# Laying out the transposed weight parts by a copy inside SBUF for one bias product of 512 columns

## The edit

The blocks are reordered to high again, high, low, whole, and ScalarE copies only the first 96 rows to cT, right after the copy of the whole block and no longer at the end of the iteration. A new DMA on SyncE's queue, issued ahead of the second read of c_bc, moves cT from 96 rows of 128 to c_lines, 24 rows (part, expert) of 512 (tile, token); the other rows of c_lines are zero. The bias is one product of 512 columns, with one mb2 of 128 columns instead of four; it waits for that DMA. At the start, three loads of bias rows replace twelve, and mb2_sb and its parts are a quarter as wide; GpSimd clears c_lines in addition.

```diff
--- before.py
+++ after.py
@@ -69,8 +69,9 @@
     DEPTH = 4
     PAIR = 2
     PARTS = 4
-    HIGH, LOW, AGAIN, WHOLE = range(PARTS)
+    AGAIN, HIGH, LOW, WHOLE = range(PARTS)
     PART = E * T
+    LINES = (PARTS - 1) * E
     assert PARTS * PART == P
 
     x_rows = x.rearrange("g (c p) d -> p (g c) d", p=P)
@@ -115,8 +116,8 @@
         w2_lo = sb("w2_lo", [P, E, D], F32R)
         mb1_sb = sb("mb1_sb", [E, D])
         mb1T = sb("mb1T", [P, E])
-        mb2_sb = sb("mb2_sb", [P, T, D])
-        mb2 = sb("mb2_parts", [P, T, D], F32R)
+        mb2_sb = sb("mb2_sb", [P, D])
+        mb2 = sb("mb2_parts", [P, D], F32R)
 
 
         x_sb = sb("x_sb", [P, 2, T, D])
@@ -152,7 +153,8 @@
         first_e = sb("first_e", [P, T, E])
         tilt = sb("tilt", [P, T, E])
         c_parts = sb("c_parts", [P, PARTS, E, T])
-        cT = sb("cT", [P, P], F32R)
+        cT = sb("cT", [WHOLE * PART, P], F32R)
+        c_lines = sb("c_lines", [P, TOK], F32R)
         c_whole = sb("c_whole", [P, P])
         c_row = nc.dram_tensor("c_row", (1, E * TOK), F32, kind="Internal").ap()
         c_bc = sb("c_bc", [P, 2, E, TOK])
@@ -246,6 +248,8 @@
         c_whole_ready = sem("c_whole_ready")
         cT_ready = sem("cT_ready")
         c_flat = sem("c_flat")
+        lines_in = sem("lines_in")
+        bias_done = sem("bias_done")
         cb_in = [sem(f"cb_in{q}") for q in range(E // PAIR)]
         h_ps = sem("h_ps")
         g_ready = sem("g_ready")
@@ -258,7 +262,7 @@
         o_ready = sem("o_ready")
         o_stored = sem("o_stored")
 
-        CLEARED, CONSTS, DIAG, SETUPS, ROUTE_STEPS = 8, 9, 11, 7, 6
+        CLEARED, CONSTS, DIAG, SETUPS, ROUTE_STEPS = 8, 10, 12, 7, 6
 
         block = ctx.enter_context(nc.Block())
 
@@ -342,6 +346,17 @@
                 columns = slice(q * PAIR * TOK, (q + 1) * PAIR * TOK)
                 sp.dma_start(c_bc[:, i.parity, q * PAIR:(q + 1) * PAIR, :].rearrange("p e t -> p (e t)"),
                              c_row[0, columns].partition_broadcast(P)).then_inc(cb_in[q], 16)
+
+            def write_lines(i):
+
+                if absent(i):
+                    return
+                sp.wait_ge(cT_ready, i.count(1, 1))
+                if i.k is None and i.c == 0:
+                    sp.wait_ge(pool_const, CONSTS)
+
+                after(sp, bias_done, i.count(1, 0))
+                sp.dma_start(c_lines[0:LINES, :].bitcast(F32), cT[:].bitcast(F32)).then_inc(lines_in, 16)
 
             def store(m, out_view):
                 if absent(m):
@@ -359,9 +374,8 @@
             sp.dma_start(W2_sb[:], W2.rearrange("(j p) d -> p j d", p=P)).then_inc(W2_landed, 16)
             sp.dma_start(w2_sb[:], w2.rearrange("e f d -> f e d")).then_inc(w2_landed, 16)
             sp.wait_ge(pool_const, CLEARED)
-            for part in (HIGH, LOW, AGAIN):
-                for t in range(T):
-                    sp.dma_start(mb2_sb[part * PART + t:(part + 1) * PART:T, t, :], mb2_rows).then_inc(b2_rows, 16)
+            for part in (AGAIN, HIGH, LOW):
+                sp.dma_start(mb2_sb[part * E:(part + 1) * E, :], mb2_rows).then_inc(b2_rows, 16)
 
             third = first.at(2)
             load(third, rows(third, x_rows), rows(third, adj_rows))
@@ -379,6 +393,7 @@
                         sp.lower_val(s.count(16, 16))
                         for q in range(E // PAIR):
                             sp.lower_val(s.count(E, PAIR * (q + 1) - 2 * E))
+                write_lines(b)
                 read_rows(b, 1)
                 read_rows(b, 2)
                 if not opened(f, 3):
@@ -468,7 +483,7 @@
                 step(n, 4, nc.gpsimd.tensor_tensor(c_parts[:, WHOLE].rearrange("p e t -> p t e"), tilt[:], chosen[:],
                                                    ALU.mult))
                 whole = c_parts[:, WHOLE].rearrange("p e t -> p (e t)")
-                both = c_parts[:, HIGH:AGAIN + 1:2].rearrange("p r e t -> p r (e t)")
+                both = c_parts[:, AGAIN:HIGH + 1].rearrange("p r e t -> p r (e t)")
                 step(n, 5, nc.gpsimd.tensor_tensor(both.bitcast(F32R), whole.unsqueeze(1).to_broadcast([P, 2, PART]),
                                                    one[:].unsqueeze(2).to_broadcast([P, 2, PART]), ALU.mult))
                 nc.gpsimd.tensor_tensor(c_parts[:, LOW].rearrange("p e t -> p (e t)"), whole,
@@ -487,6 +502,7 @@
             const(nc.gpsimd.memset(mb2_sb[:], 0.0))
             assert const.n == CLEARED
             const(nc.gpsimd.memset(lg[:], LOWEST))
+            const(nc.gpsimd.memset(c_lines[:].bitcast(F32), 0.0))
             assert const.n == CONSTS
             pool.wait_ge(eps_landed, 16)
             const(nc.gpsimd.tensor_scalar(eps1[:], eps1[:], 1.0, None, ALU.add))
@@ -587,8 +603,8 @@
                     return
                 act.wait_ge(cT_ps, n.count(1, 1))
 
-                after(act, down_done, n.count(E, 2 - E))
-                nc.scalar.activation(cT[:], bankO[:, 0:P], ACT.Copy).then_inc(cT_ready, 1)
+                after(act, lines_in, n.count(16, 0))
+                nc.scalar.activation(cT[:], bankO[0:WHOLE * PART, 0:P], ACT.Copy).then_inc(cT_ready, 1)
 
             def gelu(i, e):
                 if absent(i):
@@ -671,6 +687,7 @@
                 high(b, 3)
                 high(b, 4)
                 c_whole_copy(i)
+                cT_copy(i)
                 gelu(i, 2)
                 gelu(i, 3)
                 high(b, 5)
@@ -679,7 +696,6 @@
                 gelu(i, 4)
                 normalise(f)
                 gelu(i, 5)
-                cT_copy(i)
 
             run(act, iteration)
 
@@ -880,9 +896,9 @@
             logits(first)
             top_two(first)
             choose(first)
-            dve.wait_ge(b2_rows, 16 * 3 * T)
+            dve.wait_ge(b2_rows, 16 * 3)
             nc.vector.tensor_copy(mb2[:], mb2_sb[:]).then_inc(mb2_split, 1)
-            low_rows = slice(AGAIN * PART, (AGAIN + 1) * PART)
+            low_rows = slice(AGAIN * E, (AGAIN + 1) * E)
             dve.wait_ge(mb2_split, 1)
             nc.vector.tensor_tensor(mb2[low_rows], mb2_sb[low_rows], mb2[low_rows].bitcast(F32),
                                     ALU.subtract).then_inc(mb2_split, 1)
@@ -1049,11 +1065,10 @@
 
                 if absent(i):
                     return
-                pe.wait_ge(cT_ready, i.count(1, 1))
+                pe.wait_ge(lines_in, i.count(16, 16))
                 if i.k is None and i.c == 0:
                     pe.wait_ge(mb2_split, 2)
-                for t in range(T):
-                    mm(bankY[:, t * P:(t + 1) * P], mb2[:, t, :], cT[:], False, False)
+                mm(bankY[:], mb2[:], c_lines[:], False, False).then_inc(bias_done, 1)
 
             def output_transposes(m):
                 if absent(m):
```

## The computation

```python
x = x + gnn(layernorm(x), adj)          # ((1+eps) x + adj x) @ W1 + b1, relu, @ W2 + b2
tokens = layernorm(x)
logits = tokens @ router_w.T
rw, re = top_k(softmax(logits), 2);  rw = rw / rw.sum(-1)
combine = zeros((N, 8)); combine[arange(N)[:, None], re] = rw
out = tokens
for e in range(8):
    h = gelu(tokens @ w1[e] + b1[e])
    out = out + combine[:, e:e+1] * (h @ w2[e] + b2[e])     # b2[e]: the expert bias
x = x + out
```

## Baseline

| | |
|---|---|
| median of 3 runs | 355.48 us |
| the profiled execution's own time, its span | 357.44 us, 355.6 us |
| TensorE (PE) busy | 327.0 us, 92% |
| VectorE (DVE) busy | 296.0 us, 83% |
| ScalarE (ACT) busy | 246.2 us, 69% |
| GpSimd (POOL) busy | 190.1 us, 53% |
| mean granted TensorE clock | 0.964 |
| DMA, mean | 147 GB/s |
| TensorE's waits from 60 to 335 us | 3.4 us once for the weights from GpSimd, 1.5 us in four for z from VectorE |
| copy to cT on ScalarE | 16 times, median 0.262 us |
| reads of c_bc | 64 of 512 KB, median 5.9 us from issue to landing |
| write of c_row, 16 KB | 16 times, 1.4 us from issue to landing |

### Its profile

The page is one execution under the profiler, slowest core; times in us unless marked ns, Lnnn a source line. Parts: engine busy times, 40 slices in busy tenths (PEclk is TensorE's granted clock), DMA queues, the critical chain, the costliest instruction groups (busy, mean ns, idle before and its releaser), DMA issues.

```text
span 355.6 us, 6774 instructions
## 1 busy us (share of the span) xinstructions
PE 327.0 (92%) x1715; PEld 272.7 (77%) x1715; DVE 296.0 (83%) x961; ACT 246.2 (69%) x480; POOL 190.1 (53%) x285
## 2 busy tenths in 40 slices
PE   0859879999999999999999999999999999998785
PEld 0738668887888878888878888888888788886653
DVE  2546778979997999989898989999998989999483
ACT  1263747878685977879686869687797868676471
POOL 4433726375763838284665748384737567324300
PEclk9995969999999999999999999999999999999699
DMA  6520370918254462818162654628191726152541
GB/s 189 148 89 3 78 248 6 307 48 269 89 163 168 135 224 64 293 31 293 60 231 95 179 177 137 219 78 277 31 301 56 257 85 219 41 183 86 145 147 32
DMA packets 38363, 52.30 MB, mean 147 GB/s; under 512 B 2386, under 2 KB 30148, under 8 KB 38340
## 3 DMA queue, kind: packets, MB, share of 16 engines
q1 hardware_dynamic: 38016, 51.83, 45.6%
q10 hardware_dynamic: 324, 0.21, 0.3%
HBM read 47.57 MB, written 4.46 MB: 146 GB/s over the span
## 4 chain that ended last, share of the span: by engine, by line
PE 39%; POOL 22%; issue 16%; DVE 9%; DMA 8%; ACT 3%; SPq 1%; POOLq 0%; DVEq 0%; ACTq 0%
PE bankY L931 11%; PE bankH L931 9%; DMA adj_sb<-in_adj 8%; PE bankB L931 8%; PE bankA L931 7%; POOL rs L429 4%; POOL adj_sb L297 3%; POOL rs L411 3%; POOL xb L420 3%; DVE gc L825 2%; POOL c_parts L474 2%; POOL ve L427 2%; PE bankT L945 2%; PE bankA L988 2%; DVE z L767 1%
## 5 line engine op out<-in xcount | busy, mean ns | idle before, releaser
L833 DVE TENSOR_TENSOR gc_lo<-gc,gc_hi 128x512 fp32r<-128x512 f32 x128 | 86.4, 689 | 19.3 <-ACT gc_hi L609 19.2
L599 ACT ACTIVATE g_sb<-bankH,mb1T 128x512 f32<-128x512 f32 x128 | 87.2, 682 | 16.8 <-PE bankH L931 15.4
L825 DVE TENSOR_TENSOR gc<-g_sb,c_bc 128x512 f32<-128x512 f32 x128 | 88.4, 704 | 2.7 <-DMA c_bc<-c_row 2.7
L609 ACT ACTIVATE gc_hi<-gc 128x512 fp32r<-128x512 f32 x128 | 75.3, 625 | 3.3 <-DVE gc L825 2.4
L297 POOL TENSOR_TENSOR adj_sb<-adj_sb,diag 128x256 f32<-128x256 f32 x30 | 25.4, 867 | 82.8 <-DMA adj_sb<-in_adj 79.8
L931 PE MATMUL bankH<-zT_hi,w_lo 128*128 128x512 f32 x128 | 57.6, 450 | 0.4 <-ACT g_sb L599 0.4
L931 PE MATMUL bankY<-gc_hi,w_lo 128*128 128x512 f32 x128 | 52.8, 413 | 1.9 <-DVE gc_lo L833 1.0
L931 PE MATMUL bankH<-zT_lo,w_hi 128*128 128x512 f32 x128 | 51.4, 401 | 0.0
L931 PE MATMUL bankH<-zT_hi,w_hi 128*128 128x512 f32 x128 | 51.1, 400 | 0.0
L931 PE MATMUL bankY<-gc_lo,w_hi 128*128 128x512 f32 x128 | 50.9, 398 | 0.0
L931 PE MATMUL bankY<-gc_hi,w_hi 128*128 128x512 f32 x128 | 50.8, 397 | 0.0
(11 more groups left out here) (131 smaller groups left out, 648.2 us busy)
## 6 DMA issues: line engine op xcount, KB each, us to landing
c_bc<-c_row SPq DMA_DIRECT2D x64, 512.0 KB, 5.9
adj_sb<-in_adj SPq DMA_DIRECT2D x16, 512.0 KB, 7.6
x_sb<-in_x SPq DMA_DIRECT2D x16, 256.0 KB, 6.6
out<-o_sb SPq DMA_DIRECT2D x16, 256.0 KB, 2.3
w_sb<-in_L_ffn_w SPq DMA_DIRECT2D x2, 512.0 KB, 8.0
c_row<-c_whole SPq DMA_DIRECT2D x16, 16.0 KB, 1.4
mb_sb<-in_L_ffn_b SPq DMA_DIRECT2D x12, 4.0 KB
W_sb<-in_L_gnn_W ACTq DMA_DIRECT2D x1, 128.0 KB, 4.7
```

The costliest lines, as they stand in the source:

```text
L599: nc.scalar.activation(g_sb[:, e, :], bankH[e % 2][:], ACT.Gelu, bias=mb1T[:, e:e + 1]).then_inc(g_ready, 1)
L609: nc.scalar.activation(gc_hi[:, e % DEPTH, :], gc[:, e % DEPTH, :], ACT.Copy).then_inc(hi_ready, 1)
L825: nc.vector.tensor_tensor(gc[:, e % DEPTH, :], g_sb[:, e, :], c_bc[:, i.parity, e, :], ALU.mult).then_inc(gc_ready, 1)
L833: nc.vector.tensor_tensor(gc_lo[:, e % DEPTH, :], gc[:, e % DEPTH, :], gc_hi[:, e % DEPTH, :].bitcast(F32), ALU.subtract).then_inc(lo_read ...
```

## Measured

New time over old: 1.0128, so slower.

The changed kernel took 357.3 us, the median of 8 executions (356.13 to 358.55); the kernel before, executed beside it, took 354.98 us (349.7 to 358.41). The ratio is 1.0128, with a 95% interval from 1.0075 to 1.0181: the change makes the kernel slower by about 1.3% on that comparison, and by 0.7% on the medians (357.3 over 354.98). The ratios in this document compare only executions within 1.5% of their kernel's fastest, which for a kernel that spreads as widely as the one before leaves out its upper part; so the medians and ranges of all executions stand beside them.

The account below looks back on a forecast made before the run. The prediction took TensorE to bound the kernel where the change acts. It summed 355.5 - 4.0 (bias products) - 0.3 (start) + 0.5 (copy to cT) = 351.7 us, with a range of 348.5 to 355.5 us.

Parts of the forecast that it names:

- TensorE bounds the kernel; time taken off it comes off the span.: Around the bias TensorE runs instruction behind instruction, with only 4.9 us of waits between 60 and 335 us.
- The saving on TensorE: One bias product of 512 columns replaces four taking 0.48 us: 0.25 us saved a group, 4.0 us over 16 groups.
- What is added lies mostly off the path.: The 48 KB DMA's product comes many us later; its issue precedes c_bc reads, for which VectorE waited only 2.7 us.
- The copy to cT in front of the third GELU: On ScalarE, this 0.26 us copy also precedes the last high parts; 0.5 us is taken off the gain.
- The strongest rival of the prediction: VectorE and ScalarE set the pace; high parts come 0.26 us later 16 times: 359.7 us; slower by over 1%, chance 0.09.
- The start: Two VectorE instructions on the bias, 0.41 and 0.68 us, become a quarter as wide; 0.3 us saved is counted.
- The sum: Whole kernel: 355.5 us less 4.0 on TensorE, less 0.3 at the start, plus 0.5 for the cT copy gives 351.7.

## Afterwards

### Why the prediction was wrong

The prediction was 351.7 us, in a range from 348.5 to 355.5; 357.3 us was measured. The main cause of the slower kernel is the new 48 KB copy inside SBUF, once a group: with it the next adjacency reaches GpSimd later, and what stands behind it in GpSimd's order delays ScalarE, VectorE and TensorE in turn. With the copy left out and all else of the change kept (so that the output lacks the expert bias), the kernel took 352.6 us (347.49 to 355.06) where the changed one took 357.3 (356.13 to 358.55); with the copy added to the old kernel, whose copy to cT had been moved early, the time went from 354.13 to 357.97 us.

**"TensorE bounds the kernel; time taken off it comes off the span."** This held only in part. In the traced execution of the kernel before, TensorE lost 2.37 us in eleven groups at the transposition of z, the tokens that the router and the experts take; with the changed kernel it was 5.30. The road from the transposition of the router's weights through the adjacency load and GpSimd's work to z is as long as TensorE's own work beside it: in one group of the changed kernel 27.7 us, where TensorE's own work was 27.0. So a shorter TensorE meets it sooner, and the copy makes it longer. The list of waits that the prediction went by shows little of this, 1.5 us for z before, and the busy share nothing: in 140 to 180 us of the changed kernel the window counts

```profile
140.00:180.00 40.00, 39.47 (x214) 32.87 (x213) 36.66 (x126) 31.30 (x63) 25.14 (x36) 1.00 0.52 169
```

39.47 us of 40 as busy on TensorE (the first figure after 40.00), while the starts show 0.86 us lost at z in the two groups whose transposition of z lies in that stretch (0.19 and 0.67). A product shows as 0.39 us long though the next one can start after 0.23, and that covers short waits. The Trainium skill's page "Trainium Kernel Development and Optimization" says under "Performance Expectations" that matmul busy time is a bad metric for how close a kernel is to roofline, because matmuls are pipelined; this window agrees.

**The saving on TensorE, 0.25 us a group, 4.0 us in all.** The mechanism was right and the size too large: the one product behind short transpositions takes 0.32 us from start to start, not 0.23, and the shortest group fell by 0.17 us (19.24 to 19.07), 2.7 us over 16 groups. With the copy left out, the changed kernel's median is 1.9 us below that of the kernel before (354.49 to 352.6), and 1.5 us below that of the old kernel with the copy to cT moved early (354.13).

**"What is added lies mostly off the path."** This is the step that failed. The prediction checked the copy against the product that waits for it, and against VectorE's 2.7 us of waits for c_bc, and both were fine. It named the adjacency load behind the copy in the queue and gave it no price, though GpSimd waited 79.8 us for that load in 13 groups, and the chain that ended last had GpSimd at 22%. That wait looks harmless on an engine that is 53% busy, but behind it in GpSimd's order stand the add of (1+eps) to the adjacency and the gap between the two largest logits; behind the gap stands ScalarE's tanh of it, behind that in ScalarE's order the high parts, behind these on VectorE the output that GpSimd's residual waits for, and behind the residual on GpSimd the scale that makes z. In one group of the changed kernel it was 11.5 us from the end of the add to the end of that scale, nearly all of it GpSimd's own work. With the gap computed ahead of the add, and the copy and the late load left as they are, the changed kernel took 353.09 us, ScalarE's wait for the gap fell from 21.8 to 2.3 us, and the loss at z from 5.30 to 0.04 us; that exchange also shortens GpSimd's own work behind the add, and no run separates this from the earlier high parts. The Trainium skill's page "TensorE: Matmul & The Clock Gate" says under "Architectural detail: the array is 16× 32×32, not 1× 128×128" that the queues of ScalarE and VectorE are strictly first in, first out; the 1.75 us that ScalarE stood before one tanh of 0.21 us, with a high part ready behind it, agrees.

**The copy to cT in front of the third GELU, 0.5 us off.** Moved alone, it gave 354.13 us against 354.49 by the medians. The ratio is 1.0077 (1.0026 to 1.0129), so a small loss is not excluded; the trace shows none. The strongest rival of the prediction, that this copy makes every group's high parts late and the time 359.7 us, had the right direction and the wrong cause: in the trace of the changed kernel high parts came late behind the tanh ahead of them.

**The start, 0.3 us.** VectorE's two instructions on the bias fell from 1.10 to 0.58 us together. Whether it reaches the time is not seen: the first output transposition came at 73.8 us before and between 72.2 and 74.1 in the kernels that have the new start.

**The sum.** Over the eleven groups between the second and the thirteenth output transposition, the traced executions took 214.7 us before (93.5 to 308.2) and 215.8 us after (92.2 to 308.1). A gain of 11 times 0.17, 1.9 us, and a loss at z greater by 2.9 us (5.30 less 2.37) make a loss of 1.0; 1.1 is seen. The medians differ by more, 2.3 us; the traced execution of the kernel before took 357.44 us where its median is 354.98. In these groups the granted clock was 1.00, that is 2.4 GHz, in every trace, so the clock makes none of the difference between them: 212.2 us with the copy left out, 213.2 in the old kernel with the copy to cT early, 214.3 with the gap ahead of the add; and, with the copy and the gap behind the add, 215.9 when ScalarE issues it, 217.0 when it stands behind the loads, 218.5 in the old kernel. These are one execution each.

**What stays open.** Whether the copy costs by the 0.85 us that it holds SyncE's queue, or by its transfer beside the load, was not settled. Ahead of the loads it made the issue of the adjacency load later (6.42 us after the transposition of the weights, where it was 5.36). Issued behind the load, or by ScalarE while the load was under way, the issue was early again (5.32 and 5.34), and yet the add came 13.82 and 13.67 us after the transposition, where it is 12.85 to 13.22 us without the copy; those kernels took 356.86 and 355.84 us, the latter with a kernel before of 355.4 beside it, and both spread over more than 6 us. How 48 KB slow a load of 512 KB is not shown. The kernel before spreads from 348.32 to 358.16 us in 25 executions, and the time goes with the mean granted clock: the fastest has 0.990, the slowest 0.964, the highest and the lowest of them. In the traces the stretches at 1.2 GHz lie in the first 55 us and behind 326 us. Why an execution has more or fewer of them is not shown.

### What to carry to other kernels

Before a DMA is put into a queue, ask what stands behind it there and follow that load to its consumer; then read what stands behind the consumer in its own in-order engine, down to the engine that is full. A long wait on an engine that is half idle is free only if nothing behind it in its order is needed by a full one; to move one small instruction ahead of such a wait can be worth more than the product saved. Judge a full TensorE by the distances of its starts, group by group, and not by its busy share.

### What the runs showed of the hardware that was not expected

- A copy of 48 KB inside SBUF, from 96 rows of 512 B to 24 rows of 2 KB, holds the issuing queue for about 0.84 us (0.80 to 0.93 on SyncE in the changed kernel, 0.78 to 0.92 on ScalarE), twice as long as the load of x of 256 KB (0.40 us). Where it stood right behind the adjacency load its issue took 1.66 us in one group.
- In the traces with that copy, the adjacency reached GpSimd 13.67 to 14.05 us after the transposition of the weights, wherever the copy was issued; in those without it, after 12.85 to 13.22 us.
- A product of 512 columns takes 0.23 us from start to start behind another of its kind, and 0.32 us behind transpositions of 128 columns.
